# Set-up and end of the first stage of a graph-attention kernel rearranged, and one copy of the last 13 groups moved to another engine

## What was changed

In the set-up, rounding takes one instruction where it took two, and the field of a bucket two roundings where three comparisons stood; e_unit of the first two groups is made by VectorE and not by GpSimd; the two payload pieces are written by ScalarE. The load of the 49th group and its two stores are split into 96 and 10 partitions. VectorE's copy of the second half of a group's projection goes to ScalarE for the last 13 groups instead of the last 3. On TensorE the last group's placement is issued inside step 48 (it was in step 49), and ScalarE's read-out of the table within that step. The overflow test is made three rounds before the end of the compaction, and the last replacement is left out. One gather of the second stage that belongs to no node fetches 64 rows.

```diff
+    FILLED = -(-N // BUCKET)
...
+    HANDED = NG - 13
...
+    EVEN = LAST // 16 * 16
...
         def parts_of(g):
             return LAST if g == ND else 128
+        def stored(b):
+            return 16 * (len(range(b, ND + 1, GB)) + (b == ND % GB))
+
         def dense(g):
             return 0 <= g <= ND
...
             def load(g):
                 b, parts = g % GB, parts_of(g)
                 need(sp, sn_h, EG * (g - GB + 1))
-                sp.dma_start(n_x[0:parts, b], node_rows(x, g, parts)).then_inc(sn_x[b], 16)
+                even = parts // 16 * 16
+                if even < parts:
+                    sp.dma_start(n_x[even:parts, b], node_rows(x, g, parts)[even:parts]).then_inc(sn_x[b], 16)
+                sp.dma_start(n_x[0:even, b], node_rows(x, g, parts)[0:even]).then_inc(sn_x[b], 16)
             load(1)
             for g in range(ND + 4):
...
                 if dense(g - 2):
                     b, parts = (g - 2) % GB, parts_of(g - 2)
                     sp.wait_ge(sn_h, EG * (g - 1))
+                    if parts < 128:
+                        sp.dma_start(node_rows(h_dram, g - 2, parts)[EVEN:parts], n_h[EVEN:parts, b]
+                                     ).then_inc(sn_hout[b], 16)
+                        parts = EVEN
                     sp.dma_start(node_rows(h_dram, g - 2, parts), n_h[0:parts, b]).then_inc(sn_hout[b], 16)
                 if dense(g - 3):
                     b, parts = (g - 3) % GB, parts_of(g - 3)
                     sp.wait_ge(sn_qc, g - 2)
                     sp.wait_ge(sn_qv, g - 2)
+                    if parts < 128:
+                        sp.dma_start(node_rows(q_dram, g - 3, parts)[EVEN:parts], n_q[EVEN:parts, b]
+                                     ).then_inc(sn_qout[b], 16)
+                        parts = EVEN
                     sp.dma_start(node_rows(q_dram, g - 3, parts), n_q[0:parts, b]).then_inc(sn_qout[b], 16)
         def columns_of(tiles, count):
...
                 pool.tensor_tensor(n_bias[0:parts, b], n_half[0:parts, b], n_rstd[0:parts, b],
                                    ALU.mult).then_inc(sn_bias, 1)
-            unit(0)
-            unit(1)
             for g in range(ND + 1):
                 if g + 2 < NG:
                     unit(g + 2)
...
                                   ALU.is_equal).then_inc(se_one, 1)
                 need(dve, se_placed, g - GB + 1)
                 dve.wait_ge(se_one, g + 1)
+                if g == 0:
+                    dve.wait_ge(s_piece, 2)
                 for x in range(2):
                     dve.tensor_tensor(e_put[:, b, :, x], e_one[:], columns_of(piece_h[:, x, at], width),
                                       ALU.mult).then_inc(se_put, 1)
...
                         hot(g + 2)
                 if dense(g):
                     parts = parts_of(g)
-                    dve.wait_ge(sn_x[b], 16 * (g // GB) + 16)
+                    dve.wait_ge(sn_x[b], 16 * (g // GB) + (32 if parts % 16 else 16))
                     for j in range(EG):
                         last = dve.bn_stats(n_stats[0:parts, b, j, :], n_x[0:parts, b, j, :])
                     last.then_inc(sn_stats, 1)
-                if dense(g - 3):
+                if dense(g - 3) and g - 3 < HANDED:
                     keep(g - 3)
                 if ranked:
                     put(g)
...
                     norm(0, 4)
                 if dense(g2):
                     turn(1)
+                if g + 1 == SPANS[-1]:
+                    table_scalar(act, len(SPANS) - 2)
+                if dense(g2):
                     keep()
                 if dense(g):
                     b, parts = g % GB, parts_of(g)
...
                                    scale=-0.5).then_inc(sn_rstd, 1)
                 if dense(g1):
                     norm(4, EG)
-                if dense(g2) and g2 + 3 >= NG:
+                if dense(g2) and g2 >= HANDED:
                     keep_last()
             for g in range(ND + 3):
                 step(g)
-                if g in SPANS[1:-1] or g + 1 == SPANS[-1]:
-                    table_scalar(act, span_of(g) - (g in SPANS))
+                if g in SPANS[1:-1]:
+                    table_scalar(act, span_of(g) - 1)
                 if g == NG:
                     count_scalar(act)
...
                 last.then_inc(sn_q, 1)
             def step(g):
-                if 0 <= g - 1 < NG:
+                if 0 <= g - 1 < NG - 1:
                     place(g - 1)
                 if g < NG:
                     pe.wait_ge(se_seen, g + 1)
...
                     count(g + 1, g + 1 in SPANS)
                 if dense(g - 2):
                     turn(g - 2, 1)
+                if g == NG - 1:
+                    place(g)
+                if dense(g - 2):
                     project(g - 2, 0)
                 if dense(g - 1):
                     turn(g - 1, 0)
...
                 source = t_left[:] if r else t_row[:, 0]
                 dve.max(t_slots[:, 0, 8 * r:8 * r + 8], source).then_inc(st_top, 1)
                 dve.wait_ge(st_top, r + 1)
-                dve.match_replace(t_left[:], t_slots[:, 0, 8 * r:8 * r + 8], source, 0.0).then_inc(st_left, 1)
-                dve.wait_ge(st_left, r + 1)
+                if r + 1 < ROUNDS:
+                    dve.match_replace(t_left[:], t_slots[:, 0, 8 * r:8 * r + 8], source, 0.0).then_inc(st_left, 1)
+                    dve.wait_ge(st_left, r + 1)
                 if r == ROUNDS // 2:
                     dve.wait_ge(st_last, 1)
                     dve.wait_ge(st_count, FIELDS)
...
                     dve.wait_ge(st_bad, 2)
                     dve.scalar_tensor_tensor(t_bad[:], t_last[:], 0.0, t_full[:], ALU.is_gt,
                                              ALU.max).then_inc(st_bad, 1)
-            dve.wait_ge(st_badsum, 1)
-            dve.tensor_scalar(over_i[:], p_rank[0:1, 0:1], 0.0, None, ALU.is_gt).then_inc(s_over, 1)
+                if r == ROUNDS - 3:
+                    dve.wait_ge(st_badsum, 1)
+                    dve.tensor_scalar(over_i[:], p_rank[0:1, 0:1], 0.0, None, ALU.is_gt).then_inc(s_over, 1)
         def table_tensor(pe):
             pe.wait_ge(st_bad, 3)
...
         def attend_pool(pool):
             for b in range(GB):
-                pool.wait_ge(sn_hout[b], 16 * len(range(b, ND + 1, GB)))
+                pool.wait_ge(sn_hout[b], stored(b))
             def step(m, b):
                 k = DEEP * m + b
                 hold(pool, sa_idx, k + 1)
                 for j in range(2):
-                    pool.indirect_dma_start(a_h[:, b, j, :], None, h_dram,
-                                            bass.IndirectOffsetOnAxis(ap=a_idx[:, b, j:j + 1], axis=0)
+                    rows = 64 if isinstance(k, int) and 2 * k + j >= FILLED else SLOTS
+                    pool.indirect_dma_start(a_h[0:rows, b, j, :], None, h_dram,
+                                            bass.IndirectOffsetOnAxis(ap=a_idx[0:rows, b, j:j + 1], axis=0)
                                             ).then_inc(sa_h[b], 16)
             attend(pool, step)
...
                     dve.max(t_slots[:, 1, 8 * r:8 * r + 8], t_row[:, 1]).then_inc(st_top, 1)
                     dve.wait_ge(st_top, ROUNDS + r + 1)
                     dve.match_replace(t_row[:, 1], t_slots[:, 1, 8 * r:8 * r + 8], t_row[:, 1], 0.0).then_inc(st_left, 1)
-                    dve.wait_ge(st_left, ROUNDS + r + 1)
+                    dve.wait_ge(st_left, ROUNDS + r)
             def step(m, b):
                 k, c = DEEP * m + b, b % 2
...
             sort_sync(sp)
             sp.wait_ge(s_qpad, 16)
             for b in range(GB):
-                sp.wait_ge(sn_hout[b], 16 * len(range(b, ND + 1, GB)))
-                sp.wait_ge(sn_qout[b], 16 * len(range(b, ND + 1, GB)))
+                sp.wait_ge(sn_hout[b], stored(b))
+                sp.wait_ge(sn_qout[b], stored(b))
             either(sp, general_sync, attend_sync)
         @block.gpsimd
...
             dve.wait_ge(s_src, 32)
             then(dve.tensor_scalar(mid_f[:], e_src[:], 1.0 / BUCKET, 0.5 / BUCKET - 0.5, ALU.mult, ALU.add))
-            then(dve.tensor_scalar(mid_f[:], mid_f[:], ROUND, None, ALU.add))
-            then(dve.tensor_scalar(bucket_f[:], mid_f[:], -ROUND, None, ALU.add))
-
-            then(dve.tensor_scalar(field_f[:], bucket_f[:], 128.0, None, ALU.is_ge))
-            for f in range(2, FIELDS):
-                then(dve.scalar_tensor_tensor(field_f[:], bucket_f[:], 128.0 * f, field_f[:], ALU.is_ge, ALU.add))
+            then(dve.tensor_scalar(bucket_f[:], mid_f[:], ROUND, -ROUND, ALU.add, ALU.add))
+
+            then(dve.tensor_scalar(mid_f[:], bucket_f[:], 1.0 / 128, 0.5 / 128 - 0.5, ALU.mult, ALU.add))
+            then(dve.tensor_scalar(field_f[:], mid_f[:], ROUND, -ROUND, ALU.add, ALU.add))
             dve.nop().then_inc(s_field, 1)
             dve.scalar_tensor_tensor(col_b[:], field_f[:], -128.0, bucket_f[:], ALU.mult, ALU.add).then_inc(s_col, 1)
```

(39 more changed lines are left out.)

## The computation

```python
h = relu(layernorm(x))                     # x: 50000 x 128, f32
q = h[src] @ qW; k = h[dst] @ kW; v = h[dst] @ vW   # 50000 edges, 4 heads of 32
att = exp(clip(sum_over_head(q * k), -10, 10))
att = att / (segment_sum(att, src)[src] + 1e-8)
out = x + segment_sum(att * v, src)
```

## Where the time went without the edit

| what | before |
|---|---|
| time, median of 3 | 980.27 us |
| the profiled execution: its time, its span | 980.33 us, 978.6 us |
| busy: PE, DVE, ACT, POOL | 89%, 91%, 82%, 70% |
| VectorE's first step of the set-up on the edges (mid_f) starts | 4.49 us |
| VectorE reads the first group's counts (e_count) from | 16.32 us |
| VectorE makes one group's e_hot (128x1024 bf16), set-up | 0.69 us |
| one group to the next, ScalarE's first copies out of p_q at 242.08 and 247.56 us | 5.48 us |
| first to second count, groups without VectorE's copy, 16.32 and 21.58 us | 5.26 us |
| VectorE copies the second half out of p_q (n_q) | 0.67 us |
| a load n_x of 128 partitions, from issue to landing | 4.1 us (median of 48) |
| t_all starts; first gather starts | 290.67; 316.53 us |

### Its profile

One profiled execution on the slowest core, in us unless ns is written; L12 is line 12 of the kernel. 1 busy time (PEld: TensorE's weight loads), 2 busy tenths in 40 slices (PEclk: granted clock), 3 DMA queues, 4 the chain that ended last, 5 costly groups with the idle time before them and its releaser, 6 DMA issues.

```text
span 978.6 us, 26867 instructions
## 1 busy us (share of the span) xinstructions
PE 867.1 (89%) x6056; PEld 734.5 (75%) x6056; DVE 893.9 (91%) x3125; ACT 801.4 (82%) x2447; POOL 687.7 (70%) x967
## 2 busy tenths in 40 slices
PE   3899999999982899989999899999998999999996
PEld 1677677777762788878888787888887888888885
DVE  8999999999978789999999899999998888888887
ACT  1899999989983688878888788888887888888884
POOL 4767677776730777777777777777777777777773
PEclk9999999999996799999999999999999999999999
DMA  3588878888761566666666666666666666666663
GB/s 114 190 302 276 294 279 286 292 273 306 272 242 59 143 169 182 167 164 178 173 173 165 173 171 167 173 164 174 167 172 159 178 179 174 173 173 172 173 174 96
DMA packets 199431, 188.66 MB, mean 193 GB/s; under 512 B 21529, under 2 KB 172433, under 8 KB 199375
## 3 DMA queue, kind: packets, MB, share of 16 engines
q1 hardware_dynamic: 182991, 154.43, 50.5%
q0 software_dynamic: 16384, 33.59, 14.8%
HBM read 111.04 MB, written 76.89 MB: 192 GB/s over the span
## 4 chain that ended last, share of the span: by engine, by line
issue 31%; DVE 27%; POOL 22%; PE 10%; DMA 6%; ACT 3%; POOLq 0%; ACTq 0%; DVEq 0%
POOL a_h L871 21%; DVE n_stats L634 6%; DMA a_h<-h_rows,a_idx 5%; DVE e_count L594 4%; PE p_q L751 3%; DVE e_hot L588 2%; DVE n_q L620 2%; PE p_rank L707 2%; DVE e_put L613 2%; DVE e_one L608 1%; PE p_rank L1053 1%; DMA n_x<-in_x 1%; ACT a_off L993 1%; DVE t_left L804 1%; PE p_tab L1044 1%
## 5 line engine op out<-in xcount | busy, mean ns | idle before, releaser
L871 POOL DMA_INDIRECT a_h<-h_rows,a_idx x512 | 491.5, 960 | 183.9 <-issue 146.6
L987 ACT ACTIVATE a_T<-p_tab 128x512 f32<-128x512 f32 x256 | 152.6, 596 | 62.7 <-PE p_tab L1047 55.2
L1026 PEld LDWEIGHTS p_q<-a_res,a_hot 128*98 128x98 f32 x1024 | 139.2, 165 | 37.0 <-DVE a_mean L941 10.3
L1026 PE MATMUL p_q<-a_res,a_hot 128*98 128x132 f32 x1024 | 158.9, 278 | 8.8 <-DVE a_res L947 6.5
L993 ACT ACTIVATE a_off<-iota_f,place_col 128x98 f32<-128x98 f32 x512 | 161.9, 368 | 0.0
L671 ACT ACTIVATE n_h<-n_x,n_bias,n_rstd 128x128 f32<-128x128 f32 (+1 forms) x392 | 160.3, 481 | 0.3 <-POOL n_bias L574 0.3
L1036 PE MATMUL p_hT<-a_q,a_T 98*128 98x128 f32 x1024 | 157.2, 276 | 0.7 <-ACT a_T L987 0.7
L1044 PE MATMUL p_tab<-ident,a_h 128*128 128x128 f32 x512 | 104.4, 285 | 47.5 <-DMA a_h<-h_rows,a_idx 43.2
L1036 PEld LDWEIGHTS p_hT<-a_q,a_T 98*128 98x128 f32 x1024 | 136.3, 192 | 1.4 <-ACT a_T L987 1.1
L1053 PE MATMUL p_rank<-kv_w,a_T 128*128 128x256 f32 x512 | 133.2, 383 | 0.0
L1053 PE MATMUL p_tab<-kv_w,a_T 128*128 128x256 f32 x512 | 131.8, 380 | 0.0
(11 more groups left out here) (121 smaller groups left out, 1529.5 us busy)
## 6 DMA issues: line engine op xcount, KB each, us to landing
a_q<-q_rows SPq DMA_DIRECT2D x256, 98.0 KB
a_x<-in_x SPq DMA_DIRECT2D x255, 98.0 KB
out<-a_out SPq DMA_DIRECT2D x255, 98.0 KB
n_x<-in_x SPq DMA_DIRECT2D x48, 512.0 KB, 4.1
h_rows<-n_h SPq DMA_DIRECT2D x48, 512.0 KB, 5.0
q_rows<-n_q SPq DMA_DIRECT2D x48, 512.0 KB, 5.0
a_h<-h_rows,a_idx POOLq DMA_INDIRECT x512
n_x<-in_x SPq DMA_DIRECT2D x1, 424.0 KB
```

The costliest lines, as they stand in the source:

```text
L871: pool.indirect_dma_start(a_h[:, b, j, :], None, h_dram, bass.IndirectOffsetOnAxis(ap=a_idx[:, b, j:j + 1], axis=0)).then_inc(sa_h[b], 16)
L987: act.activation(a_T[:, bh % 2].rearrange("p a b -> p (a b)"), p_aT[bh % 2][:], ACT.Relu).then_inc(sa_Tc, 1)
L1026: last = pe.matmul(p_sum[0:BUCKET, j * W:(j + 1) * W], a_hot[:, bp, j, :], a_res[:, c, j, :], start=True, stop=True)
```

## Timing with the edit

New time over old: 0.9898, so faster.

The changed kernel takes 969.22 us (median of 5 runs, 968.57 to 970.63) where the kernel before, run beside it, takes 979.41 us (978.54 to 980.88). The ratio is 0.9898, 95% interval 0.9886 to 0.9910: 10.2 us faster, give or take about 1.2 us.

A forecast was written before the change was run, and what follows sets the result against it. Waits before the gathers were taken to run through VectorE (set-up), TensorE and ScalarE's copy (late groups) and one last load: 3.8 - 0.5 + 4.2 + 1.2 = 8.7 us, 980.3 - 8.7 = 971.6, 8 in 10 between 968.5 and 975.5.

The forecast's parts named there:

- Set-up: Before the first count: e_unit on VectorE, fewer steps and pieces on ScalarE start every group some 3.8 us earlier.
- fewer steps and the pieces on ScalarE: In the set-up: fewer rounding and field steps save about 1.2 us, moving the pieces to ScalarE about 0.7.
- The last 13 groups: Late first-stage groups: ScalarE's extra copy takes about 0.5 us against 0.41 idle; nothing to 1 us lost, 0.5 taken.
- End of the stage: First stage's end: the split last load no longer holds VectorE; placement and t_low near 285.8 instead of 290.05, 4.2 us.
- End of the compaction: Last replacement (0.55) and test (0.16) leave the path, other engines' branch (1.29) goes under the rounds: 1.2 us won.
- The second stage stays: Second stage: paced by GpSimd's gathers, so its time was expected to stay the same.

## Review

### Why the prediction was right in direction and short by 1.5 us

The forecast was 971.6 us, a sum of 8.7 us against a kernel then at 980.27 us. Measured were 969.22 us and 10.2 us against 979.41 us in the same runs. Range and direction held, the sum was 1.5 us short, and some of its terms were wrong.

The main cause, stated outright: two pieces of about equal size, both ahead of the second stage. The set-up lets the first group be counted 4.18 us earlier (12.14 against 16.32 us). From the second group's count to the read-out of the table another 4.63 us were won: 0.37 us by ScalarE's first copy of group 45 (of groups 0 to 48; 258.42 us after the second count instead of 258.79) and 4.26 us from there to the read-out (5.42 instead of 9.68 us). The largest part shown of these is that the last placement and the read-out are issued earlier in TensorE's and ScalarE's programs: with that order alone undone the read-out came 3.04 us later (284.38 against 281.34 us) and the kernel took 973.7 us on a chip where the kernel before took 981.3. With the load of the last group in one transfer in both, undoing the order costs 1.77 us.

- **Set-up, forecast 3.8 us, measured 4.2.** The mechanism was right. While GpSimd makes e_unit (the one-hot tables of the first two groups, weighted), VectorE's next steps are held: pay_f took 2.26 us before and takes 0.56 now, mid_f, with one input, 1.94 and 0.36. With only this work given back to GpSimd, another step (place_f) took 2.26 instead of 0.56 us and the first count came 2.08 us later; the forecast had 1.9 for it. The rest, fewer steps and the pieces on ScalarE, was put at 1.9 and is the remainder of 2.1, which no run undid. The Trainium skill, page "SBUF — State Buffer", section "Who interferes with whom", says that VectorE and GpSimd share one pair of SBUF ports as an exclusive lock, and that a VectorE instruction with two SBUF inputs contends with a GpSimd one that reads SBUF. By that rule the held instruction waits until GpSimd's is done; the trace agrees, with 2.26 us for place_f against 0.56.
- **The last 13 groups, forecast 0.5 us lost: wrong in sign, and small.** The step that failed: that ScalarE's extra copy of the projection's second half, against 0.41 us of idle time per group, would cost. The groups went from 5.48 to 5.43 us each, and from the second count to group 45 the kernel gained 0.37 us. ScalarE does become the limit, but its 5.43 us per group are less than what a group took before. VectorE's relief of about 0.6 us per group was partly eaten as well: e_one, no longer behind the copy, now falls into GpSimd's e_unit and takes 0.78 us where it took 0.41. With the copies given back to VectorE in ten groups the read-out of the table came only 0.10 us later.
- **End of the stage, forecast 4.2 us: right in size, with too much put on the load.** From group 45's first copy to the read-out of the table 4.26 us were won. The forecast opened with the load of the last group (10.82 us) holding VectorE until 282.90 us and named the reordering only as what comes next. Both were needed and they overlap: with the load alone whole again the read-out of the table came 1.47 us later, with the order alone undone 3.04 us, with both 3.24 us. What is left to the kernel before, 1.08 us, was in no term of the forecast: VectorE's copy behind the late statistics made TensorE wait 1.05 us, its granted clock fell to 0.50, and its next two projections took 1.79 and 1.73 us instead of the 1.06 and 1.15 us with load and order both undone. This is read from two traces; no run undid the copy under the old order. The new path was forecast as it is: the read-out follows ScalarE's second n_hT copy at once. That the load is slow for its 106 partitions all runs agree on (10.82, 11.05 and 10.78 us for 424 KB, against a median of 4.1 us for 512 KB on 128). The Trainium skill, page "DMA: Bandwidth & Descriptors", section "Why a DMA increments its semaphore by 16 and not by 1", says that a transfer uses the largest number of DMA engines, up to 16, that divides the slowest dimension of both its sides, which for 106 would be 2 and for 96 all 16. The trace agrees: from 276.5 to 278 us, while that load was under way in the kernel before, the mean busy share of the 16 engines was 0.12, about 2 of 16, at 49 GB/s. The two stores of that group, split like the load, were put back by no run.
- **End of the compaction, forecast 1.2 us, measured 1.42** (from the read-out to the first gather, 26.48 us before and 25.06 after). The mechanism was as said, by the two chains of waits: the last replacement and the test leave the path, and the 1.29 us of the other engines' branch are no longer on it. No run undid this part.
- **"The second stage stays", missed by 0.8 us.** From first to last gather it does stay (646.3 us before, 645.6 after, 644.8 to 647.0 in the experiments). But the last gather, with 64 rows instead of 128, lands after 3.32 us instead of 4.10, and nothing is left behind it to hide that. With 128 rows given back it took 4.14 us, and the stretch from there to the end 15.7 us again.

So the shortfall is made of the last 13 groups (put at -0.5 and in fact a small gain), the last gather (0.8), and 0.2 to 0.4 us each in the set-up and the compaction. Together these are more than the 1.5 us: they are taken from single traces, which differ by 11.8 us where the medians differ by 10.2, and whose second stage alone scatters by 2 us.

### What to carry to other kernels

Where engines run in program order, look at the last round by itself: what the next stage wants from it can stand behind work that nobody waits for, and moving one placement and one read-out took no further instruction and won 1.8 to 3.0 us here. When several waits end near the same point, undo them one at a time and together; here 1.47 and 3.04 us made 3.24, so neither number alone is the worth of its part in the kernel before. An engine whose work is taken away gains the whole of it only if what moves up does not run into another engine's hold.

### What was not expected of the hardware

A late transfer can cost more than its own delay, by TensorE's clock. With the load of the last group whole again, TensorE waited 1.36 and then 1.46 us, and its granted clock was 0.50 of full speed (1.2 GHz) from 282 to 284 us; the placement took 1.03 us instead of 0.63. In the kernel before it waited 0.87 and then 1.05 us near the same point, and the clock was 0.50 from 286 to 288 us. A single wait need not do it: with only the last placement and the read-out put back in their old places 1.79 us of waiting were followed by a projection of 1.06 us, and the granted clock stayed at 1.00 from 285 to 290 us.
